# Expert tiles of a mixture layer: rows transposed by DMA, and 128-row tiles for the remainders

**Profiler page.** The page is one execution under the profiler, slowest core; times in us unless marked ns, Lnnn a source line. Parts: engine busy times, 40 slices in busy tenths (PEclk is TensorE's granted clock), DMA queues, the critical chain, the costliest instruction groups (busy, mean ns, idle before and its releaser), DMA issues. The chain is left out here.

```text
span 772.8 us, 20976 instructions
## 1 busy us (share of the span) xinstructions
PE 740.4 (96%) x6881; PEld 645.5 (84%) x6882; DVE 391.9 (51%) x746; ACT 447.0 (58%) x875; POOL 224.1 (29%) x333
## 2 busy tenths in 40 slices
PE   5999999799888999999999999999999999998996
PEld 3877777698677999989998999899998999886885
DVE  5788885588996333223322333233323332227777
ACT  3777676478645666555655566556655565444442
POOL 3000000110004244454444444445345442231110
PEclk9999999999998999999999999999999999999999
DMA  6477765475545111111111111111111111318774
GB/s 251 136 224 251 232 217 191 138 245 151 194 139 168 61 48 48 48 48 52 43 48 54 48 41 48 54 48 47 48 48 48 48 48 35 110 52 263 233 214 157
DMA packets 37199, 88.37 MB, mean 114 GB/s; under 512 B 5520, under 2 KB 13840, under 8 KB 37040
## 3 DMA queue, kind: packets, MB, share of 16 engines
q1 hardware_dynamic: 24016, 46.25, 17.9%
q0 software_dynamic: 13152, 41.69, 17.5%
HBM read 58.83 MB, written 29.10 MB: 114 GB/s over the span
## 5 line engine op out<-in xcount | busy, mean ns | idle before, releaser
L634 ACT ACTIVATE hidden<-bank,b_columns 128x256 f32<-128x256 f32 x440 | 183.9, 471 | 229.8 <-PE bank L1254 226.4
L1254 PE MATMUL bank<-tile_rows_T,expert_weights 128*128 128x256 f16 x2640 | 303.4, 276 | 4.6 <-DMA tile_rows_T<-rows_T_scratch 3.8
L1277 PE MATMUL bank<-expert_weights,hidden_parts 128*128 (+1 forms) x2640 | 297.0, 273 | 1.2 <-DVE hidden_parts L960 1.2
L1254 PEld LDWEIGHTS bank<-tile_rows_T,expert_weights 128*128 (+1 forms) x2640 | 260.8, 99 | 37.9 <-issue 5.1
L1277 PEld LDWEIGHTS bank<-expert_weights,hidden_parts 128*128 128x128 f16 x2640 | 256.5, 98 | 30.5 <-DVE hidden_parts L960 1.5
L960 DVE SCALAR_TENSOR_TENSOR hidden_parts<-hidden,hidden_parts 128x512 f16<-128x512 f32 x220 | 145.9, 689 | 196.4 <-ACT hidden_parts L639 187.8
L639 ACT ACTIVATE hidden_parts<-hidden 128x512 f16<-128x512 f32 x220 | 132.6, 631 | 0.0
L466 POOL DMA_INDIRECT expert_out_scratch<-y_rows,scatter_rows x78 | 85.9, 1101 | 65.4 <-POOL scatter_rows L462 52.1
L450 POOL DMA_INDIRECT tile_rows<-rows_scratch,gather_rows x78 | 78.4, 1006 | 46.7 <-POOL gather_rows L445 32.9
L967 DVE SCALAR_TENSOR_TENSOR y_rows<-bank,b_rows 128x512 f32<-128x512 f32 x39 | 27.0, 691 | 119.5 <-PE bank L1277 116.9
L506 ACT ACTIVATE expert_weights<-weight_stage 128x1024 f32 (+1 forms) x38 | 39.9, 1056 | 25.9 <-DMA weight_stage<-in_wts 15.2
(11 more groups left out here) (147 smaller groups left out, 465.6 us busy)
## 6 DMA issues: line engine op xcount, KB each, us to landing
weight_stage<-in_wts POOLq DMA_DIRECT2D x20, 512.0 KB, 4.7
expert_weights<-in_x SPq DMA_DIRECT2D x16, 512.0 KB, 5.2
weight_stage<-in_wts SPq DMA_DIRECT2D x16, 512.0 KB, 4.4
rows_scratch<-normed_parts SPq DMA_DIRECT2D x8, 512.0 KB, 2.9
rows_T_scratch<-normed_T SPq DMA_DIRECT2D x8, 512.0 KB, 6.5
base_scratch<-expert_weights SPq DMA_DIRECT2D x8, 512.0 KB, 3.4
tile_rows_T<-rows_T_scratch SPq DMA_DIRECT2D x16, 256.0 KB, 4.7
weight_stage<-base_scratch SPq DMA_DIRECT2D x16, 256.0 KB, 4.9
```

Of the source, the lines that this page charges most:

```text
L634: ins = A(hb[:, k, i * TILE:(i + 1) * TILE], bank[UP_B[k]][:, i * TILE:(i + 1) * TILE], ACT.Silu, bias=b1s[:, ds(eb + (2 * k + i), 1)], sc ...
L1254: ins = mm(bank[UP_B[k]][:, i * TILE:(i + 1) * TILE], Wt[:, ds(e4 + c, 1), a, col:col + P].rearrange("p a n -> p (a n)"), xt[:, q, 2 * m + ...
L1277: ins = mm(bank[Y_B[q]][:, h * C:(h + 1) * C], hs[:, q, a, i, h * P:(h + 1) * P], Wt[:, ds(e4 + (2 + i // 4), 1), m, i % 4 * C:(i % 4 + 1) ...
```

**Starting point.**

| | before |
|---|---|
| median of 3 runs | 773.42 us (773.09 to 774.53) |
| profiled execution | 774.54 us, span 772.8 us |
| TensorE busy | 740.4 us, 96% |
| ScalarE busy | 447.0 us, 58% |
| VectorE busy | 391.9 us, 51% |
| GpSimd busy | 224.1 us, 29% |
| mean granted TensorE clock | 0.984 of full |

**Computes.**

```python
xn = layernorm(x)
q = relu(q) + EPS; k = relu(k) + EPS          # per batch of 512 rows
attn = q @ (k.T @ v) / (q @ k.sum + EPS)
logits = relu(xf @ Wr1 + br1) @ Wr2 + br2
tg, ti = top_k(softmax(logits), 2); tg = softmax(tg / 2)
out = silu(xf @ Ws1 + bs1) @ Ws2 + bs2        # shared expert, 256 -> 1024 -> 256
for e in range(8):
    h = silu(xf @ We1[e] + be1[e]) @ We2[e] + be2[e]
    out += sum(tg * (ti == e)) * h
return x + attn @ W_out.T + b_out + out
```

**Change tried.** The transposes on TensorE, their bank and ScalarE's copy are gone; SyncE issues DMA transposes from the gathered rows straight to the tile's operand. The expert stage has 32 tiles of 256 rows and 7 of 128 rows (NP and NSG); VectorE computes the places for that order, and the experts of the tiles go through one matmul with the identity. The seven small tiles are unrolled, with TensorE's expert numbers loaded between the halves of earlier `down` products. In the last attention batch, the rounding of kx and of kv_out stands ahead of two weight chunks on ScalarE and VectorE.

```diff
 TILE = 256
-NT = (2 * ROWS + E * (TILE - 1)) // TILE
+COLS = (2 * ROWS + E * (P - 1)) // P
+NSG = E - 1
+NP = (COLS - NSG) // 2
+NT = NP + NSG
 NS = ROWS // TILE
 N1 = NS // 2
 N2 = N1 + NT
 NALL = NT + NS
-COLS = NT * 2
...
+            def rows_T(j, q, turn, pair=True):
+
+                sp.wait_ge(xg_in[q], turn * 32 + 32 if pair else (turn + NP // 2 + 1) * 16)
+                sp.wait_ge(up_ps, j * 4 + (N1 - 1) * 4)
+                sp.sem_inc(xt_turn, 1)
+                for h in range(2 if pair else 1):
+                    sp.dma_start_transpose(out=xt[:, q, :, h * P:(h + 1) * P], in_=xg[:, q, h, :]).then_inc(xt_in[q], 16)
+
+            def opening(g, q, rows_ahead=True, chunks_ahead=True, tile_ahead=False):
                 J = g * 2 + q
...
                 if chunks_ahead:
                     chunks(J + 1)
+                if tile_ahead:
+                    rows_T(0, 0, 0)
                 sp.wait_ge(y_ev, J + 3)
                 sp.dma_start(shared(base_s, g, q), ysb[:, q, :]).then_inc(y_st[q], 16)
...
-            opening(N1 // 2 - 1, 1, rows_ahead=False, chunks_ahead=False)
+            opening(N1 // 2 - 1, 1, rows_ahead=False, chunks_ahead=False, tile_ahead=True)
+            rows_T(1, 1, 0)
+            with sp.Fori(1, NP // 2) as g:
+                for q in range(2):
+                    rows_T(g * 2 + q, q, g)
+            for j in range(NP, NT):
+                rows_T(j, j % 2, j // 2, pair=False)
...
             def gather(g, q):
                 j = g * 2 + q
-                pool.wait_ge(tr3_d, j + 1)
-                pool.tensor_copy(idxc[:, q, :], list_i[:, ds(j * 2, 2)]).then_inc(idx_d, 1)
+                k = g * 32 + 32
+                pool.wait_ge(xt_in[q], k)
+                pool.tensor_copy(idxc[:, q, :], list_i[:, ds(j * 2, 2)]).then_inc(idx_d[q], 32)
                 for r in range(2):
                     pool.wait_ge(rows_st[r], (NB // 2 + 1) * 16)
-                pool.wait_ge(idx_d, j + 1)
+                pool.wait_ge(idx_d[q], k)
...
+            def gather_single(j):
+                q, g = j % 2, j // 2
+                pool.wait_ge(xt_in[q], (g + NP // 2 + 2) * 16)
+                pool.tensor_copy(idxc[:, q, 0:1], list_i[:, j + NP:j + NP + 1]).then_inc(idx_d[q], 32)
+                pool.wait_ge(idx_d[q], g * 32 + 32)
+                pool.indirect_dma_start(
+                    out=xg[:, q, 0, :], out_offset=None, in_=rows_d[:, :],
+                    in_offset=bass.IndirectOffsetOnAxis(ap=idxc[:, q, 0:1], axis=0)).then_inc(xg_in[q], 16)
+
+            def scatter_single(j):
+
+                q = j % 2
+                pool.wait_ge(sc_st, (j + NP) * 16)
+                pool.wait_ge(y_ev, j + (N1 + 3))
+                pool.tensor_copy(idxs[:, q, 0:1], dst_i[:, j + NP:j + NP + 1]).then_inc(ids_d[0], 1)
+                pool.wait_ge(ids_d[0], j + (N1 + 3))
+                pool.indirect_dma_start(
+                    out=ys_d[:, :], out_offset=bass.IndirectOffsetOnAxis(ap=idxs[:, q, 0:1], axis=0),
+                    in_=ysb[:, q, 0:C], in_offset=None).then_inc(sc_st, 16)
+            for j in range(NP - 4, NT):
+                if j + 4 < NT:
+                    gather_single(j + 4)
+                if j < NP:
+                    scatter(j // 2, j % 2)
+                else:
+                    scatter_single(j)
...
-            def rows_T(j, q):
-
-                act.wait_ge(tr3_d, j + 3)
-                A(xt[:, q, :, :].rearrange("p s n -> p (s n)"), bank16(T_B), ACT.Copy).then_inc(xt_d, 1)
...
                 q_part(b + 1, h)
-            chunk(b, 2)
             b = NB - 1
             kxT_hi(b)
+            chunk(b - 1, 2)
+            kvo_hi(b)
             chunk(b, 1)
-            kvo_hi(b)
             chunk(b, 2)
             act.preload_act_table(ACT.Silu)
...
+            def silus_single(J, q, eb, after_pair=False):
+
+                for k in range(3):
+                    if k < 2:
+                        act.wait_ge(up_ps, J * 4 + 2 * k + 2)
+                        act.wait_ge(h_lo, J * 4 + (k + 3 if after_pair else 2 * k - 2))
+                        b = 2 * (1 - q) + k
+                        for i in range(4):
+                            ins = A(hb[:, b, i * P:(i + 1) * P], bank[UP_B[b]][:, i * P:(i + 1) * P], ACT.Silu,
+                                    bias=b1s[:, ds(eb + (4 * k + i), 1)], scale=1.0 / (S_X * S_W))
+                        ins.then_inc(h_d, 2)
+                    if k > 0:
+                        act.wait_ge(h_d, J * 4 + 2 * k)
+                        A(hs[:, q, 0, 4 * k - 4:4 * k, 0:P], hb[:, 2 * (1 - q) + k - 1, :].rearrange("p (i n) -> p i n", n=P),
+                          ACT.Copy, scale=S_H).then_inc(h_hi, 2)
...
                 q_part(b + 1, h)
-            chunk(b, 2)
             b = NB - 1
             kxT_lo(b)
+            chunk(b - 1, 2)
+            kvo_lo(b)
             chunk(b, 1)
-            kvo_lo(b)
             attend(b, 1, b // 2, LAST_B)
             chunk(b, 2)
             chunk(b, 3)
...
+                link(V.tensor_tensor(ta, ranks[:, 0:NG, :], by_expert(full), ALU.is_ge))
+                V.tensor_scalar(passed[:, 0:2 * E - 1], after[:, 1:2 * E], iota_h[:, 0:1], None, ALU.is_le)
+                link(V.tensor_tensor(L, ta, by_expert(jump), ALU.mult))
+                V.tensor_reduce(ej[:, 0:1], passed[:, 0:2 * E - 1], AX.X, ALU.add)
+                link(V.tensor_tensor(ta, L, by_expert(after[:, 0:E]), ALU.add))
+                V.tensor_scalar(ej[:, 1:2], ej[:, 0:1], E - 0.5, -float(E), ALU.is_gt, ALU.mult)
+                link(V.scalar_tensor_tensor(out=tb, scalar=float(P), in0=ta, in1=ranks[:, 0:NG, :], op0=ALU.mult, op1=ALU.add))
+                V.tensor_tensor(ej16[:, 0:1], ej[:, 0:1], ej[:, 1:2], ALU.add).then_inc(te_d, 1)
...
+            def tile_experts():
+
+                dve.wait_ge(te_ps, 1)
+                for k, by in enumerate((1, CE, 8)):
+                    ins = V.tensor_scalar(et[:, k, 0:COLS], bank[R_B][0:1, 2 * P:2 * P + COLS], float(by), float(by),
+                                          ALU.mult, ALU.add)
+                ins.then_inc(et_d, 1)
...
+            def up_single(J, q, e4, after_pair):
+                for k in range(2):
+                    pe.wait_ge(h_d, J * 4 + (k - 1 if after_pair else 2 * k - 6))
+                    for i in range(4):
+                        col = (4 * k + i) * P
+                        for n, (c, a, m) in enumerate(cam):
+                            ins = mm(bank[UP_B[2 * (1 - q) + k]][:, i * P:(i + 1) * P],
+                                     Wt[:, ds(e4 + c, 1), a, col:col + P].rearrange("p a n -> p (a n)"),
+                                     xt[:, q, 2 * m + c, 0:P], start=(n == 0), stop=(n == 5))
+                    ins.then_inc(up_ps, 2)
+
...
+            def expert_of(j):
+                return pe.value_load(et[0:1, 1, ds(j * 2, 1)], min_val=0, max_val=CE * E)
+
+            def expert_up(j, q, turn, e4=None):
+                if e4 is None:
+                    e4 = expert_of(j)
+                pe.wait_ge(xt_in[q], turn * 32 + 64)
                 up(j + N1, q, e4)
 
-            def closing_up(J, q, turn):
+            def closing_up(J, q, turn, **kind):
                 pe.wait_ge(xs_in[q], turn * 16 + (N1 // 2 + 1) * 16)
-                up(J, q, 0)
-
-            def down(J, q, e4):
+                up(J, q, 0, **kind)
+
+            def down_half(J, q, e4, h):
+                for n, (i, a, m) in enumerate((i, a, m) for i in range(8) for a, m in THREE):
+                    ins = mm(bank[Y_B[q]][:, h * C:(h + 1) * C], hs[:, q, a, i, h * P:(h + 1) * P],
+                             Wt[:, ds(e4 + (2 + i // 4), 1), m, i % 4 * C:(i % 4 + 1) * C].rearrange("p a n -> p (a n)"),
+                             start=(n == 0), stop=(n == 23))
+                return ins
+
+            def down(J, q, e4, row_halves=(0, 1), between=None):
                 pe.wait_ge(h_lo, J * 4 + 8)
                 pe.wait_ge(y_ev, J + 1)
-                for h in range(2):
-                    for n, (i, a, m) in enumerate((i, a, m) for i in range(8) for a, m in THREE):
-                        ins = mm(bank[Y_B[q]][:, h * C:(h + 1) * C], hs[:, q, a, i, h * P:(h + 1) * P],
-                                 Wt[:, ds(e4 + (2 + i // 4), 1), m, i % 4 * C:(i % 4 + 1) * C].rearrange("p a n -> p (a n)"),
-                                 start=(n == 0), stop=(n == 23))
+                for h in row_halves:
+                    if h == 1 and between is not None:
+                        between()
+                    ins = down_half(J, q, e4, h)
                 ins.then_inc(y_ps, 1)
...
+            pe.wait_ge(te_d, 1)
+            mm(bank[R_B][0:1, 2 * P:3 * P], ej16[:, 0:1], ident[:, :], start=True, stop=True).then_inc(te_ps, 1)
...
             down(N1 - 2, 0, 0)
-            rows_T(0, 0, 0)
             down(N1 - 1, 1, 0)
-            pe.wait_ge(xt_d, 1)
-            rows_T(1, 1, 0)
             pe.wait_ge(w_lo, 2 + NCH)
```

(171 more changed lines are left out.)

9 lines of the change are left out of this document (1 added, 8 removed).

**After the run.** Faster: a run takes 6.5% less time than it did.

The changed kernel takes 724.05 us (median of 4 runs, 722.84 to 724.81) against 773.41 us before: ratio 0.9352, 95% interval 0.933 to 0.9373, so 49.4 us less. Predicted were 718 us.

A forecast was written before the change was run, and what follows sets the result against it. TensorE, busy without a gap from 270 to 690 us, was taken as the bound. Sum: 773.4 - 54 (expert tiles) - 3 (last scatter) - 2 (kx) + 1 (places) + 3 (first-tile stall) = 718 us, range 710 to 732.

The forecast's parts named there:

- The period of a 256-row tile (10.93 to 10.48 us): Expert stage: without eight TensorE transposes (0.45 us), each 256-row tile falls from 10.93 to 10.48 us; gathers and scatters should fit.
- the feared way to slower: Expert loop: DMA transposes slow or blocking gathers and scatters; at 14 us per tile about 830 us; slower given 0.09.
- The room for a tile's transposes: Expert loop: two DMA transposes may take 15.7 us, but one queue must finish them every 10.5 us; they stay hidden.
- The cost of a 128-row tile (5.29 us): Expert stage: 24 down matmuls (2.62 us) plus 48 up matmuls at 0.056 us (2.67 us), for each of 7 tiles.
- The late first tile (+3): Expert stage start: first DMA transpose stands behind the base load on SyncE, so TensorE stalls, +3 us.
- One last scatter instead of two (-3): After the last tile: one scatter instead of two removes most of the 3.8 us wait for closing rows, -3 us.
- The rounding of kx ahead of the chunks (-2): Last kx rounding no longer queues behind a weight chunk: about -2 of its 3.8 us wait.
- The longer place computation (+1): VectorE's longer computation of the places for the new tile order costs about +1 us.
- -1 was forecast: Opening before the expert stage: kx rounding about -2 us and longer place computation about +1 us.

**Why the prediction was right, and where its terms were off.**

The main cause: TensorE is busy without a gap through the expert stage, and the change takes work off it. Seven tiles of 128 rows cost 6.28 us each where a 256-row tile costs 10.48, together 29 us; eight transposes less per tile shorten each period from 10.93 to 10.48 us, 17 us over 39 tiles. With the DMA transposes alone, on 39 tiles of 256 rows, the kernel took 762.25 us; with the small tiles, their order of places and the moved chunks as well, 724.05 us. The 29 us are read from the timelines; no run has the small tiles alone.

- **The period of a 256-row tile (10.93 to 10.48 us):** right. The changed kernel and the one with the DMA transposes alone both show 10.48 us. GpSimd's gathers and scatters kept up, and the transposes (1.22 us of SyncE's queue for 128 rows, median of 71) stayed hidden: after the first tile TensorE waits for none. So the feared way to slower, a loop that follows slow DMA transposes at 14 us a tile, did not come true. The room for a tile's transposes is an `up` and two `down` products, 15.7 us; the prediction's words name one `up` more than its figure holds.
- **The cost of a 128-row tile (5.29 us):** this term was mis-sized. `down` was right (2.64 us), but `up` took 25.5 us for the seven, 3.64 us each, not 2.67. The estimate took 0.056 us a matmul from the transposes on TensorE, which choose no expert; here each `up` takes the addresses of its expert's weights from registers, with 32 register instructions of 46 ns on TensorE's own sequencer. A 256-column `up` has as many and shows no cost of them behind matmuls of 109 ns; a 128-column one does. With the weights at fixed addresses and all matmuls kept, the seven took 18.8 us, 6.7 us less, and the kernel 717.38 us. The term alone is larger than the whole miss of 6 us.
- **The late first tile (+3):** the forecast was a stall because SyncE issues the first DMA transposes behind a base load. The wait was sized well (3.43 us), its consequence was missed. Behind it the granted clock was 0.50, the lower of its two levels, 1.2 GHz, up to 254 us, and the first two `up` products took 13.2 us instead of 10.5, 2.7 more. With the first tile's transposes one shared tile earlier the wait was split into 1.63 and 1.73 us, the clock stayed at 1.00 and the kernel took 721.95 us. The 2.1 us less fit the 2.7 us of the slow stretch that went, though the two ratios' intervals overlap. The wait itself did not get shorter, so it comes from the chain of gather and transpose for the first two tiles as well as from SyncE's order.
- **One last scatter instead of two (-3):** as forecast, a little small; no run changed it alone, but with the DMA transposes alone, which keep two last scatters, the wait for the closing rows was 4.85 us. The wait for the closing rows fell from 3.85 to 1.03 us, and the `up` behind it from 7.08 to 5.41 us; the closing stretch is 4.4 us shorter.
- **The rounding of kx ahead of the chunks (-2):** the size came out, but not in the place forecast, which was the 3.8 us wait for kx. That wait went, and 0.9 us for kv_out and 2.8 us for a SiLU stand in its place. The gain comes later: VectorE begins to choose the experts of the rows at 159.50 us instead of 163.48. With the old order put back it begins at 162.85, TensorE's last two shared `down` products start 2.8 to 4.2 us later, and about 1.6 us of that is given back in the first expert tile's wait and the slow `up` products behind it. The kernel took 726.01 us, 2.0 more.
- **The longer place computation (+1):** VectorE's stretch for it is 7.2 us (181.94 to 189.16) against 5.7 before (185.82 to 191.56), 1.5 more. It was not tested alone, but TensorE shows no cost of it: with the old order of the chunks, these `down` products start at 238.79 us with the old computation and at 238.82 with the new one.

The two misses, 6.7 and 2.7 us, left the sum only 6 us low. The closing tiles made up 1.4 us. The opening up to those `down` products made up more: it came out 5.7 us shorter (240.32 to 234.64; 4.3 and 4.4 in two other runs of that order), where -1 was forecast. That part was luck.

Of matmuls of 128 columns the Trainium skill (TensorE: Matmul & The Clock Gate, "Back-to-back issue gap") states about 81 ns each for a sustained stream with a weight load before every one. The changed kernel's last five `up` products, at 80 to 83 ns, look like it, but 48 such pairs with fixed addresses ran at 56 ns here; the measurement decides, and taking the addresses from registers made the difference.

**What to carry to other kernels.**

When TensorE has no gaps, price a change in its own instructions, and take the price from rows with the same kind of address: short matmuls with weights chosen by a register can cost more (80 to 83 ns here instead of 56). When a transpose moves from TensorE to DMA, look at the first tile, where nothing hides the gather and transpose in front of it. A wait of TensorE costs more than its length if the matmuls behind it run at the lower clock (3.43 us cost 2.7 us more here), so read the granted clock behind each wait.

**What was not expected of the hardware.**

The granted clock around the first tile's wait (stretch, length, busy time by engine, PEclk), in the changed kernel:

```profile
core 0: us, PE busy (x) PEld busy (x) DVE busy (x) ACT busy (x) POOL busy (x), PEclk, DMA share, GB/s
243.00:245.10 2.10, 2.10 (x21) 1.80 (x19) 0.00 (x0) 0.00 (x0) 0.01 (x1) 1.00 0.61 177
245.20:248.70 3.50, 0.08 (x1) 0.00 (x0) 1.02 (x2) 0.00 (x0) 0.00 (x0) 0.83 0.74 154
248.70:251.20 2.50, 2.49 (x12) 1.75 (x13) 0.00 (x0) 0.00 (x0) 1.40 (x3) 0.50 0.54 157
251.20:254.00 2.80, 2.80 (x15) 1.91 (x13) 0.00 (x0) 0.84 (x2) 0.89 (x2) 0.50 0.61 141
254.00:262.00 8.00, 8.00 (x74) 7.10 (x72) 3.40 (x5) 7.62 (x18) 2.31 (x4) 0.98 0.27 68
```

and with the first tile's transposes issued one shared tile earlier, where the same idle time stands in two parts:

```profile
246.50:248.20 1.70, 0.07 (x2) 0.04 (x2) 0.00 (x0) 0.00 (x0) 0.04 (x1) 1.00 0.96 274
248.20:253.60 5.40, 5.38 (x48) 4.56 (x48) 1.72 (x3) 3.34 (x8) 2.06 (x3) 1.00 0.56 165
253.60:255.30 1.70, 0.00 (x0) 0.00 (x0) 0.89 (x2) 1.70 (x5) 0.10 (x1) 1.00 0.45 91
255.30:260.70 5.40, 5.39 (x48) 4.61 (x48) 1.79 (x3) 3.59 (x9) 3.50 (x5) 1.00 0.40 100
```

After one idle stretch of 3.4 us the clock was 0.50 for over 5 us of matmuls; after two of 1.7 us it stayed at 1.00.

The first two 128-row `up` products, each behind a `down` of 48 matmuls, took 2.98 and 2.97 us, and the five behind a `down` of 24 took 3.86 to 3.97 us. That fits a sequencer which gets ahead during the longer `down`; no run tested it. The Trainium skill (TensorE: Matmul & The Clock Gate, "Architectural detail: the array is 16× 32×32, not 1× 128×128") gives TensorE a queue of 64 instructions, which no run here shows.

GpSimd's first gather took 4.30 us to issue in the changed kernel, where the median of that line is 0.98 and the longest before was 1.66. It took 4.30 or 4.31 in all four kernels with 128-row tiles, and 1.58 with the DMA transposes alone. In the run with the earlier transposes it stands in the chain in front of the first tile. What held it stays open.
